# Two graph layers on 4096 nodes: ScalarE's leading work shared with GpSimd and VectorE, and the queues of the first stage reordered

### What does this kernel compute?

```python
def layer0(x, real_edge_mask, fake_edge_mask, W1, b1, W2, b2):
    _, idx = jax.lax.top_k(fake_edge_mask.astype(jnp.float32), N_NEIGHS)   # 16
    res = jnp.sum(x[idx], axis=1) / N_NEIGHS
    h = jax.nn.relu((x + res) @ W1 + b1)                                   # 512 wide
    return h @ W2 + b2

def layer1(s, adjacency, Wq, Wk, Wv):
    q, k, v = s @ Wq.T, s @ Wk.T, s @ Wv.T
    mask = adjacency.T
    scores = jnp.where(mask, q @ k.T, NEG)
    attn = jnp.where(mask, jax.nn.softmax(scores, axis=1), 0.0)
    return attn @ v

h = jnp.maximum(_layernorm(x), 0.0)
x = x + layer0(h, adj, adj, W1, b1, W2, b2)
h = jnp.maximum(_layernorm(x), 0.0)
x = x + layer1(h, adj, Wq, Wk, Wv)
```

### Which lines change?

- In the lead GpSimd makes the lower halves of the layer norm instead of VectorE. VectorE turns the counts of chunks 3, 5 and 7 into masks (`near_first_dve`), ScalarE those of the other five.
- TensorE counts all eight chunks first and then sums the picks; before, sums stood between the counts.
- ScalarE's layer norm is cut into the standard deviation (`ln0_std`) and the rest, node block by node block (`ln0_h`); VectorE takes the statistics of the later node blocks behind the last pick of block 0.
- The upper half of the weights is copied by VectorE instead of ScalarE.
- From block 1 on the order of scans, picks, lower halves, masks, `turn_pads` and `turn_reach` is another on VectorE, ScalarE and TensorE, with separate orders for blocks 1, 2 and 3. The column of sums `spread` has twice the places, so that a sum waits for the table of the block before the last. SyncE's loads of rows for blocks 1 to 3 are cut at other places.

The core of the diff (the DVE queue is shown for the lead, for block 1 and for blocks 4 to 7):

```diff
+ON_DVE = (3, 5, 7)
...
+            for i in range(NB):
+                pool.wait_ge(h_hi_ready, i + 1)
+                c = FIRST[i]
+                nc.gpsimd.tensor_tensor(h_lo[:, c * E:(c + 1) * E, :], h_f[i % LN],
+                                        h_hi[:, c * E:(c + 1) * E, :], ALU.subtract).then_inc(h_ready, 1)
...
+            def near_first_dve(c):
+
+                dve.wait_ge(picks_ready, c - 1)
+                for e in range(E):
+                    t = c * E + e
+                    dve.wait_ge(tile_counted, t + 1)
+                    nc.vector.tensor_scalar(near[:, c % 2, e, :], far[:, t % 2, :], float(PICK), None,
+                                            ALU.is_le).then_inc(count_read_dve, 1)
 
             def pick(b, c):
 
                 g = b * NB + c
-                dve.wait_ge(near_ready, g + 1)
+                if b == 0 and c in ON_DVE:
+                    dve.wait_ge(count_read_dve, tiles_by(c * E + E - 1, True))
+                else:
+                    dve.wait_ge(near_ready, chunks_act(g))
...
-            def split_h(i):
-                dve.wait_ge(h_hi_ready, i + 1)
-                c = FIRST[i]
-                nc.vector.tensor_tensor(h_lo[:, c * E:(c + 1) * E, :], h_f[i % LN],
-                                        h_hi[:, c * E:(c + 1) * E, :], ALU.subtract).then_inc(h_ready, 1)
...
             ln0_a(0)
             scan(0, 0)
             ln0_b(0)
+            ln0_a(2)
             pick(0, 0)
-            ln0_a(2)
-            pick(0, 1)
             scan(0, 1)
             scan(0, 2)
-            split_h(0)
-            split_h(1)
+            pick(0, 1)
             ln0_b(2)
+            near_first_dve(3)
             pick(0, 2)
-            ln0_a(4)
-            scan_all(1)
+            scan(1, 0)
             pick(0, 3)
-            split_h(2)
-            split_h(3)
-            ln0_b(4)
+            near_first_dve(5)
             pick(0, 4)
-            ln0_a(6)
-            scan_all(2)
+            scan(1, 1)
+            scan(1, 2)
             pick(0, 5)
-            split_h(4)
-            split_h(5)
-            ln0_b(6)
+            near_first_dve(7)
             pick(0, 6)
-            scan_all(3)
-            split_h(6)
             pick(0, 7)
             pad_first()
-            split_h(7)
+            ln0_a(4)
+            scan_all(2)
+            ln0_b(4)
+            ln0_a(6)
+            scan_all(3)
+            ln0_b(6)
             pad_rows(1)
...
             def w_low(n):
+                dve.wait_ge(w_loaded[n], 16)
+                nc.vector.tensor_copy(w_split[n][0], w_f[n]).then_inc(w_hi, 1)
                 dve.wait_ge(w_hi, n + 1)
                 nc.vector.tensor_tensor(w_split[n][1], w_f[n], w_split[n][0], ALU.subtract).then_inc(w_lo, 1)
 
             pick(1, 0)
-            for b in range(1, NB):
+            hid_low(0)
+            pick(1, 1)
+            w_low(0)
+            w_low(1)
+            pick(1, 2)
+            pick(1, 3)
+            scan_all(4)
+            w_low(2)
+            w_low(3)
+            w_low(4)
+            pick(1, 4)
+            pick(1, 5)
+            scan_all(5)
+            add_residual(0)
+            weights_low()
+            scale_h(0)
+            pick(1, 6)
+            scan_all(6)
+            pick(1, 7)
+            scan(7, 0)
+            h_low(0)
+            scan(7, 1)
+            scan(7, 2)
+            pad_rows(2)
+            hid_low(1)
+            pick(2, 0)
+            q_low(0)
+            v_low(0)
+            pick(2, 1)
+            pick(2, 2)
+            pick(2, 3)
...
+            for b in range(4, NB):
                 more = b < NB - 1
...
                 hid_low(b - 1)
                 q_low(b - 2)
                 v_low(b - 2)
+                pick(b, 3)
+                scan_all(4 * b + 2)
                 pick(b, 4)
-                scan_all(4 * b + 2)
                 pick(b, 5)
+                scan_all(4 * b + 3)
                 pick(b, 6)
-                scan_all(4 * b + 3)
+                scan(4 * b + 4, 0)
                 pick(b, 7)
-                scan_all(4 * b + 4)
-                add_residual(b - 1)
+                scan(4 * b + 4, 1)
+                scan(4 * b + 4, 2)
                 if more:
                     pad_rows(b + 1)
+                scan(4 * b + 5, 0)
+                add_residual(b - 1)
                 scale_h(b - 1)
+                scan(4 * b + 5, 1)
+                scan(4 * b + 5, 2)
                 if more:
                     pick(b + 1, 0)
                     pick(b + 1, 1)
                 h_low(b - 1)
-                scan_all(4 * b + 5)
                 if more:
                     pick(b + 1, 2)
-                    pick(b + 1, 3)
             hid_low(NB - 1)
...
                     act.wait_ge(counted, k + 1)
-                    if k >= E:
-                        act.wait_ge(reach_turned, k // E)
+                    if k >= 2 * E:
+                        act.wait_ge(reach_turned, k // E - 1)
                     with nc.allow_low_precision(reason="whole numbers within 2048"):
                         nc.scalar.activation(past[k % 2], past[k % 2], ACT.Sign,
-                                             accum_out=spread[:, k % E:k % E + 1]).then_inc(summed, 1)
+                                             accum_out=spread[:, k % (2 * E):k % (2 * E) + 1]).then_inc(summed, 1)
...
             near_first(0)
             near_first(1)
-            ln0(0)
+            ln0_std(0)
             near_first(2)
+            ln0_h(0)
+            ln0_std(2)
+            near_first(4)
             for n, w in enumerate((W1, W2, Wq, Wk, WvT)):
                 load_w(n, w)
-            ln0(2)
-            near_first(3)
-            near_first(4)
+            ln0_h(1)
+            near_first(6)
+            ln0_h(2)
             sum_signs(0)
-            ln0(4)
-            near_first(5)
-            near_first(6)
+            ln0_h(3)
             sum_signs(1)
-            ln0(6)
-            near_first(7)
+            ln0_std(4)
+            ln0_h(4)
+            ln0_h(5)
             sum_signs(2)
+            ln0_std(6)
+            ln0_h(6)
             sum_signs(3)
-            w_high(0)
-            w_high(1)
+            ln0_h(7)
             act.wait_ge(b_loaded, 32)
+            hid_high(0)
             near_rows(1, 0)
-            hid_high(0)
             near_rows(1, 1)
+            near_rows(1, 2)
+            near_rows(1, 3)
             for b in range(1, NB):
...
-                    load_xres(1)
                     sum_signs(7)
+                    hid_high(1)
                     near_rows(2, 0)
-                    near_rows(2, 1)
-                    sum_signs(8)
-                    hid_high(1)
                     q_high(0)
...
                 near_rows(b, 5)
...
+                    sum_signs(13 if b == 3 else 4 * b + 2)
                 for c in range(HC):
                     relu(b - 1, c)
-                sum_signs(4 * b + 2)
-                near_rows(b, 6)
                 near_rows(b, 7)
-                sum_signs(4 * b + 3)
-                sum_signs(4 * b + 4)
...
+                    sum_signs(4 * b + 3)
+                    sum_signs(4 * b + 4)
                 std_h(b - 1)
                 store_x1(b - 1)
                 relu_h(b - 1)
...
                 if more:
                     near_rows(b + 1, 0)
...
+                if more:
                     near_rows(b + 1, 1)
+                if b >= 4:
+                    sum_signs(4 * b + 5)
+                load_xres(b)
                 h_high(b - 1)
-                load_xres(b)
...
                 if more:
                     near_rows(b + 1, 2)
-                sum_signs(4 * b + 5)
                 if b == NB - 1:
                     for jb in range(NMASK):
                         load_mask(0, jb)
                 hid_high(b)
+                if more:
+                    near_rows(b + 1, 3)
                 q_high(b - 1)
                 v_high(b - 1)
-                if more:
-                    near_rows(b + 1, 3)
                 store_q(b - 1)
...
             pe.wait_ge(masks_ready, 3)
-            for c in range(3):
+            for c in range(NB):
                 count_chunk(c)
-            for n in range(5):
+            count_total()
+            for n in range(NB):
                 sum_picks(0, FIRST[n])
-                count_chunk(n + 3)
-            count_total()
-            sum_picks(0, FIRST[5])
-            sum_picks(0, FIRST[6])
-            sum_picks(0, FIRST[7])
             pe.wait_ge(consts_ready, 5)
+            add_self(0)
             turn_pads(1)
-            add_self(0)
             turn_reach(1)
             for b in range(1, NB):
                 more = b < NB - 1
...
                 up_all(b - 1)
                 sum_picks(b, 2)
                 sum_picks(b, 3)
+                if more and b >= 4:
+                    turn_pads(b + 1)
                 if b == 1:
                     pe.wait_ge(w_lo, 4)
```

(171 more changed lines are left out.)

### Where does the old version spend its time?

One profiled execution on the slowest core, in us unless ns is written; L12 is line 12 of the kernel. 1 busy time (PEld: TensorE's weight loads), 2 busy tenths in 40 slices (PEclk: granted clock), 3 DMA queues, 4 the chain that ended last, 5 costly groups with the idle time before them and its releaser, 6 DMA issues.

```text
span 1257.8 us, 19702 instructions
## 1 busy us (share of the span) xinstructions
PE 1119.2 (89%) x6933; PEld 677.2 (54%) x6933; DVE 876.7 (70%) x976; ACT 688.9 (55%) x724; POOL 353.4 (28%) x188
## 2 busy tenths in 40 slices
PE   5577848787878798999899999999999999999988
PEld 1233524343434354545466666666666666666677
DVE  5646675656564642168988888988988988889870
ACT  5766465555555565154554655555546645655464
POOL 0002100111101012010443453444434434444455
PEclk8788979898889898999999999999999999999989
DMA  9212231313131300212100020110201200201010
GB/s 339 91 34 84 84 134 51 134 51 135 51 123 62 101 29 23 92 54 72 43 25 26 26 75 25 57 43 25 75 17 30 79 17 25 77 23 58 8 34 17
DMA packets 66649, 80.13 MB, mean 64 GB/s; under 512 B 4016, under 2 KB 50480, under 8 KB 66608
## 3 DMA queue, kind: packets, MB, share of 16 engines
q1 hardware_dynamic: 25200, 48.90, 11.7%
q10 hardware_dynamic: 41408, 30.68, 7.6%
HBM read 66.98 MB, written 12.58 MB: 63 GB/s over the span
## 4 chain that ended last, share of the span: by engine, by line
issue 69%; POOL 20%; PE 6%; ACT 3%; POOLq 1%; DVE 1%; ACTq 0%; DMA 0%; DVEq 0%
POOL region L384 16%; POOL region L372 2%; POOL region L369 2%; ACT v_lo L777 1%; PE ps L1299 1%; PE ps L1301 1%; PE ps L1300 1%; ACT region L795 1%; PE ps L1129 1%; PE ps L1074 1%; PE ps L1079 1%; PE ps L1077 0%; ACT region L782 0%; ACTq L900 0%; DMA region<-in_adj_cols 0%
## 5 line engine op out<-in xcount | busy, mean ns | idle before, releaser
L384 POOL TENSOR_TENSOR region<-region 128x1024 f16<-128x1024 f32 x128 | 291.7, 2280 | 405.7 <-ACT region L1034 405.6
L1129 PE MATMUL ps<-region 128*128 128x512 fp8e4 x1024 | 251.0, 406 | 63.7 <-DVE region L540 62.6
L1033 ACT ACTIVATE region<-region 128x1024 f16 (+1 forms) x128 | 135.2, 1056 | 292.1 <-DVE region L685 281.3
L1299 PE MATMUL ps<-v_hi,region 128*128 (+1 forms) x1024 | 281.0, 274 | 4.1 <-ACT region L1046 3.5
L1301 PE MATMUL ps<-v_hi,region 128*128 (+1 forms) x1024 | 280.6, 274 | 0.0
L1300 PE MATMUL ps<-v_lo,region 128*128 (+1 forms) x1024 | 279.9, 273 | 0.0
L1284 PE MATMUL ps<-region,kT_hi 128*128 (+1 forms) x1024 | 265.7, 381 | 8.9 <-DVE region L540 4.7
L1129 PEld LDWEIGHTS ps<-region 128*128 128x128 f16 x1024 | 104.9, 104 | 200.3 <-issue 97.5
L650 DVE SCALAR_TENSOR_TENSOR region<-region,ps 128x512 f32 (+2 forms) x256 | 168.5, 682 | 52.7 <-PE ps L1284 49.2
L663 DVE TENSOR_TENSOR region<-region 128x1024 f32<-128x1024 f32 x112 | 184.9, 1651 | 18.7 <-DVE region L650 13.3
L685 DVE TENSOR_TENSOR region<-region,ps 128x1024 f32 (+1 forms) x128 | 153.6, 1212 | 12.5 <-PE ps L1313 12.5
(11 more groups left out here) (119 smaller groups left out, 1056.5 us busy)
## 6 DMA issues: line engine op xcount, KB each, us to landing
region<-in_adj_cols SPq DMA_DIRECT2D x64, 256.0 KB, 5.2
region<-in_adj ACTq DMA_DIRECT2D x64, 256.0 KB, 2.7
region<-in_adj SPq DMA_DIRECT2D x28, 512.0 KB, 3.4
x_scratch<-region ACTq DMA_DIRECT2D x8, 512.0 KB, 2.6
q_scratch<-region ACTq DMA_DIRECT2D x8, 512.0 KB, 2.8
region<-q_scratch SPq DMA_DIRECT2D x8, 512.0 KB, 4.3
region<-x_scratch SPq DMA_DIRECT2D x8, 512.0 KB, 3.5
out<-region SPq DMA_DIRECT2D x8, 512.0 KB, 3.1
```

Of the source, the lines that this page charges most:

```text
L384: nc.gpsimd.tensor_tensor(p_lo[:, slot], p_f[:, slot % 2], p_hi[:, slot], ALU.subtract).then_inc(p_ready, 1)
L1033: nc.scalar.activation(p_hi[:, slot], place, ACT.Exp)
L1129: nc.tensor.matmul(agg[:, d, :], half[:, c * E + e, d * P:(d + 1) * P], picked8[:, b % 2, c * E + e, :], start=(first and e == 0 and half ...
L1299: nc.tensor.matmul(acc[:, e, 0:D + 1], hi, v_hi[:, tile, 0:D + 1], start=first, stop=False)
```

### What were the times without the change?

| what | value |
|---|---|
| time, median of three runs | 1259.11 us (1257.58 to 1262.02) |
| profiled execution: own time, span | 1259.55 us, 1257.8 us |
| busy over the span: PE, DVE, ACT, POOL | 1119.2, 876.7, 688.9, 353.4 us |
| PE busy in 0 to 30, 30 to 60, 60 to 90 us | 16.26, 17.37, 23.60 us; granted clock 0.83, 0.81, 0.79 |
| PE busy in 150 to 180 us | 13.84 us; granted clock 0.66 |
| PE busy in 260 to 340, 340 to 420, 420 to 500 us | 62.26, 66.89, 66.01 us; granted clock 0.91, 0.92, 0.89 |
| PE busy in 600 to 1258 us | 642.64 us; granted clock 0.99 |
| DMA busy share in 0 to 30 us | 1.00, 339 GB/s |

### What happened to the run time?

Faster: a run takes 6.2% less time than it did.

The change makes the kernel faster: 1181.63 us (median of four runs, 1176.81 to 1186.02) against 1260.13 us, also of four, a ratio of 0.938 with a 95% interval of 0.934 to 0.942. The profiled execution took 1182.51 us with a span of 1180.5 us.

What follows compares the result with a forecast made beforehand. The prediction took TensorE's waits for late masks and lower halves in the first 550 us or so as the reducible time, attention untouched: 5 + 14 + 38 = 57 us saved, so 1202 us, range 1172 to 1238 us.

Steps and rivals of the forecast that it cites:

- the mechanism that the prediction named: First 550 us or so: TensorE waits for masks and lower halves that ScalarE and VectorE deliver late because of queue order.
- The lead, 5 us forecast: Lead: twelve mask reads to VectorE, splits off it; counting ends well before 82 us, layer norm arrives last; only 5 us.
- The start of block 2, 14 us forecast: Block 2: the lower half of the sum comes ahead of two scans and four picks; 14 of 16 us waiting saved.
- Blocks 2 to 7, 38 us forecast: Blocks 3 to 7 in the prediction: lower-half and table waits, 58.1 us together, mostly removed; 38 us after new waits.
- a third for new waits: Blocks 3 to 7: VectorE's and ScalarE's work comes nearer to TensorE's, so new waits give a third back.
- The way, "moving scans behind the lower half": Blocks 3 to 7: scans behind the lower half, pads and table ahead, should remove most of 58.1 us of waits.
- The rival, 1275 us: Lead 20 us longer, layer norm late, GpSimd's splits slow VectorE, block order only moves waits; 1275 us; slower 0.05.

### Why was the prediction right, and where its terms were off?

The prediction was 1202 us in a range of 1172 to 1238 us. The direction and the range held; the gain of 78.5 us was 38% larger than the 57 us forecast.

**The main cause of the gain** is where the short steps that release TensorE stand in the queues of ScalarE and VectorE, which is the mechanism that the prediction named. The lower half of the sum of picked nodes, 1.2 us of work, stood behind a pick that waited for a late mask, and the table's pads behind the residual. In the kernel before, moving the halves alone ahead of the scan and the late mask gave 28.0 us (1232.0 us), the pads' maximum ahead of the residual another 20.2 us (1211.8 us), and the fourth scan of a block around the residual about another 9 us (1202.6 us); from the other side, putting the lower half behind one late pick again in four blocks of the kernel after cost 21.8 us (1203.45 us) and four waits of 5.1 us. The kernel before at the start of a block, from its timelines of ScalarE, VectorE and TensorE (start, duration, instruction, idle before):

```profile
357.22 1.91 ACT L818 ACTIVATE region<-region 128x2048 bf16<-128x2048 bf16 x1 [6.25 <-DVE region L422]
...
359.13 1.00 ACT L823 ACTIVATE region<-ps 128x1024 f16<-128x1024 f32 x1
...
362.83 1.13 ACT L808 ACTIVATE region<-ps,region 128x1024 uint8<-128x1024 f32 x1
```
```profile
364.00 0.69 DVE L440 TENSOR_TENSOR region<-region 128x512 uint32<-128x512 uint32 x1 [6.21 <-ACT region L808]
364.61 1.22 DVE L540 SCALAR_TENSOR_TENSOR region<-ps,region 128x1024 f16<-128x1024 f32 x1
```
```profile
351.19 1.06 PE L1139 MATMUL ps<-ident,region 128*128 128x128 f16 x16
...
365.97 8.86 PE L1129 MATMUL ps<-region 128*128 128x512 fp8e4 x32 [8.48 <-DVE region L540]
...
379.89 7.07 PE L1129 MATMUL ps<-region 128*128 128x512 fp8e4 x32
```

The sum is complete at 352.3 us (351.19 + 1.06, L1139). ScalarE makes the upper half (L823) only at 359.13 us, behind a sum of signs that waited 6.25 us for a scan. VectorE could make the lower half (L540) at 360.1 us, but its next instruction is a pick, and it stands idle 6.21 us until that pick's mask is made at 363.96 us. TensorE waits 8.48 us. After the change the halves come first: for the same block VectorE starts the lower half at 313.00 us, TensorE begins at 317.00 us and does not wait at all. VectorE and TensorE there:

```profile
313.00 1.23 DVE L561 SCALAR_TENSOR_TENSOR region<-ps,region 128x1024 f16<-128x1024 f32 x1 [1.01 <-ACT region L897]
```
```profile
317.00 7.07 PE L1221 MATMUL ps<-region 128*128 128x512 fp8e4 x32
```

The Trainium skill, "PSUM — Partial Sum Buffer", section "Engine vs sequencer instructions", states that the queues of ScalarE and VectorE "are strict FIFO"; the trace agrees: in the kernel before VectorE idled 6.21 us in front of the pick, with the lower half behind it whose inputs had been ready for 3.9 us when the pick began (364.00 less 360.13).

The pads in the kernel before, one block earlier, on VectorE and TensorE:

```profile
332.25 1.22 DVE L546 TENSOR_TENSOR region<-ps,region 128x1024 f32<-128x1024 f32 x1
...
335.57 0.68 DVE L458 SCALAR_TENSOR_TENSOR region<-ps,region 16x512 uint8<-16x512 f32 x1
```
```profile
327.82 0.39 PE L1099 MATMUL ps<-ident,region 128*16 128x128 f16 x4
...
336.40 0.59 PE L1107 MATMUL ps<-ident,step 128*128 128x512 f16 x1 [4.63 <-DVE region L458]
```

TensorE had turned the pads at 328.2 us, but their maximum (L458) came 3.3 us behind the residual's start (L546), and the table (L1107) waited 4.63 us.

**The lead, 5 us forecast: 5.2 us measured, in part by luck.** The forecast was that with reads and splits taken off ScalarE and VectorE the counting would end well before 82 us, but the layer norm would then come last. That was right: the last count's total came at 52.1 us instead of 82.3 us, and the sums then waited 7.1 us for GpSimd's splits. But the kernel after with the whole old lead took 1183.4 us against 1181.6 us and began block 1 at 100.5 us, against 97.0 to 99.0 us in three traces with the new lead. So of the 5.2 us the new sharing of counts and splits gives 1.5 us by the pair of traces compared here, and up to 3.4 us by the others. The other 3.7 us belong to what the run with the old lead shares with the kernel after; most of it, 2.9 us, is TensorE's wait for the first sum's lower half ahead of block 1, which fell from 7.1 to 4.2 us in both.

**The start of block 2, 14 us forecast: 13.5 us measured.** There TensorE waited 16.2 us for the lower half, behind two scans and four picks. It was made at 173.68 us and is now made at 150.14 us, before the projections end, and the wait is gone. In the stage around it TensorE's idle time fell by 15.8 us while its busy time rose by 2.3 us; 13.5 us is what the two leave.

**Blocks 2 to 7, 38 us forecast: 57.5 us measured. This is the term that was mis-sized.** It was taken as the two waits, for the lower half (39.3 us) and for the table (18.8 us), less a third for new waits, the clock left to the range. By the busy times of these blocks, TensorE's idle time fell by 43.1 us and its busy time by 14.4 us (298.5 to 284.1 us). The wait for the lower half is gone (but for 2.9 us at the first scores, 4.7 us before) and 2.2 us of the table's are left; new waits of 14.6 us came, a quarter of the 58.1 us and not a third, 9.8 us of them ahead of the pads' transposes and 4.3 us ahead of the down product.
**The way, "moving scans behind the lower half", was not what the change does, and alone it would not have done.** That move gave 28.0 us on the kernel before; the wait for the lower half fell from 62.6 to 7.1 us, but 18.3 us came up before the down product, 8.3 us more before the pads and 3.1 us more before the table, 29.7 us in all. The trace shows the chain for the down product: ScalarE's sum of signs waited 4.35 us for the late scan, with masks and relus behind it. For the pads and the table it is not shown step by step. The change takes the scan ahead instead, into the time in which VectorE waits for the table and the residual, and puts the lower half ahead of the last early pick. So new waits took back half of what was removed in the simple move and a quarter in the whole order; the third that was forecast lies between.

**The rival, 1275 us** (a lead 20 us longer, GpSimd's splits slowing VectorE, waits in the blocks that only move; by its own 20 us it would be 1279 us): the lead got shorter; the slowing is there (at the end of this text), but the lead is shorter all the same; waits that move are half of it in the simple move and a quarter in the whole order, as above.

What stays open: from the kernel before with the three moves, 1202.6 us, to the kernel after, 1181.6 us, are 21 us, of which 5.7 us lie ahead of block 1 by the traces. The rest is spread over block 2's own order (one wait of 8.9 us goes to 3.7 us), the layer norm's lower half ahead of the projections (9.8 us to 0.3 us) and the other places; these were not tried one by one. One of them is the doubled column of sums: ScalarE's sums of signs waited 36.6 us for the table from 185 to 560 us in the kernel before, 21.8 us from 185 to 500 us with the three moves, and not at all in the kernel after. What it is worth by itself is not shown. Putting back TensorE's own order in blocks 4 to 6 of the kernel after cost 2.5 us, within the spread of the runs.

### What carries over to other kernels?

Where the matrix engine waits for a short step of another engine, look at what that engine did just before it: if it stood idle for something that the short step does not need, the step stands in the wrong place of an in-order queue, and moving it adds no work. Then follow where the wait goes: moving one block of work behind the urgent step brought 29.7 us of other waits up here, so put the long, unhurried work into the time in which its engine would wait anyway. Where the clock falls behind each wait, count with more than the sum of the waits: here 14.4 us on top of 43.1 us.

### What did the runs show of the hardware?

GpSimd and VectorE blocked each other in the lead. Timelines of VectorE and GpSimd in the kernel after:

```profile
67.71 4.22 DVE L426 TENSOR_TENSOR_SCAN region<-region 128x1024 bf16<-128x1024 uint8 x1
71.96 4.03 DVE L430 TENSOR_TENSOR_SCAN region<-region 128x1024 bf16<-128x1024 uint8 x1
```
```profile
67.63 2.15 POOL L389 TENSOR_TENSOR region<-v_lo,region 128x1024 f16<-128x1024 f32 x1 [9.62 <-ACT region L856]
70.69 3.16 POOL L389 TENSOR_TENSOR region<-v_lo,region 128x1024 f16<-128x1024 f32 x1 [0.91 <-ACT region L856]
```

The scan that began 0.08 us behind a split took 4.22 us instead of 2.28 us: to the end of the split at 69.78 us, and then 2.15 us, about its usual time. The split that began in the middle of that scan took 3.16 us instead of 2.12 us: to the end of the scan at 71.93 us, and then 1.92 us. So in this stretch the later one waits until the earlier one has ended; the two scans lost 3.6 us together. The kernel before has the same in its blocks: a scan of 4.25 us began at 352.44 us, inside a GpSimd instruction that ended at 354.55 us, and took 2.14 us from there.

The Trainium skill, "SBUF — State Buffer", section "Who interferes with whom", states that a VectorE instruction with two SBUF inputs contends with a GpSimd instruction that reads SBUF, because its second input comes through the shared read interface, and calls the shared port pair an exclusive lock. The trace agrees for a scan with two SBUF inputs, with its 4.22 us instead of 2.28 us.
